# Four heads' scores in one phase, slope products as weight columns, row maxima written into their own bank, a new phase order

## The edit

Four edits come together. (1) `st` is a phase of four heads instead of two: it takes four banks at once, and the four strips' matmuls stand side by side; `mx` stays with two. There are 8 phases fewer in a step (148 for 156). (2) Slope times g is a third extra weight column (131, 12 and 259 columns), made in the setup; `scaled_g` goes, and `rounded_g` copies g of the four heads with one instruction. (3) `row_maxima` writes the masked scores over the bank that they came from, as f32, and no longer waits for its second last predecessor; one `picked` tile is left for the GATs. (4) `TURNS` is another order.

```diff
+AT_ONCE = {"mx": 2, "st": 4}
-TURNS = ("t2 b2 m2 t m b m b m b2 t m2 b m b2 m b m b3 m b a2 m a b2 m2 b a m s b a b2 a m b2 m2 s a2 s3 a m s a m s a b s a b a b "
-         "s b2 m b m b2 m3 a m b m2 s m2 a2 b m a m3 b2 a b m2 a2 m a3 m a2 m4 a m2 a m2 a m a b p2 m b3 m b2 p m3 a2 m a p a m "
-         "a m a p2 a p2 a3")
+TURNS = ("b2 t m3 t b m b m t b2 m t b3 m4 b4 m b a2 m b m b a m b a m b2 s b a2 b m b s m a s2 a2 s m s2 a s b2 a b a s b m b3 "
+         "m b m2 a2 m2 s b m a b m a b m a2 b2 m2 a2 m2 a m a m a m a2 m4 a2 m a b p2 m2 b2 m b2 m b p m a4 m2 p a m a p a2 p a "
+         "p a p")
...
-        V0, V3 = H0 + 3, F + 3
-        w0_sb = sb("w0_sb", [P, KF, H0 + 2])
+        V0, V3 = H0 + 4, F + 4
+        w0_sb = sb("w0_sb", [P, KF, H0 + 3])
...
-        picked = {s: sb("picked_" + s, [P, 2, N], BF16) for s in ("0", "10", "11", "b")}
+        picked = sb("picked", [P, 2, N], BF16)
...
-        PAIRS = range(HG // 2)
+        def heads_of(kind, p):
+            w = AT_ONCE[kind]
+            return range(w * p, w * p + w)
+        parts = {kind: range(HG // w) for kind, w in AT_ONCE.items()}
...
                 def scores(g, t, p):
-                    heads = (2 * p, 2 * p + 1)
+                    heads = heads_of("st", p)
...
-                act.activation(low_exp(idx, j), bank(("low", idx))[:], ACT.Exp, bias=scaled_g[:, idx, j:j + 1])\
+                act.activation(low_exp(idx, j), bank(("low", idx))[:], ACT.Exp, bias=f_and_g(idx)[2][:, j:j + 1])\
...
             dve.wait_ge(dots, N_DOTS)
+            dve.tensor_scalar(w0_sb[:, :, H0 + 2], w0_sb[:, :, H0 + 1], SLOPE_0, None, ALU.mult).then_inc(constants, 1)
+            dve.tensor_scalar(wo3_sb[:, :, F + 2], wo3_sb[:, :, F + 1], SLOPE_3, None, ALU.mult).then_inc(constants, 1)
+            dve.tensor_scalar(wa[:, :, 2 * H3:3 * H3], wa[:, :, H3:2 * H3], SLOPE_3, None, ALU.mult).then_inc(constants, 1)
+            dve.wait_ge(constants, NP_ + N_CONST - 2)
...
-            def shrunk_g(b, first, last):
-                s, slope = stream_and_slope(first)
-                for i in range(first, last):
-                    dve.tensor_scalar(scaled_g[:, i, :], f_and_g(i)[1], slope, None, ALU.mult)\
-                       .then_inc(sig.raised("scaled_g_" + s, i), 1)
-                    dve.tensor_copy(g_r[:, i, :], f_and_g(i)[1]).then_inc(sig.raised("g_r_" + s, first) if i == last - 1 else
-                                                                          sig.raised("g_part_" + s, i), 1)
+            def rounded_g(first, last, g):
+                s = stream_and_slope(first)[0]
+                dve.tensor_copy(g_r[:, first:last, :], g).then_inc(sig.raised("g_r_" + s, first), 1)
...
             def row_maxima(b, g, t, p):
-                for hh in (2 * p, 2 * p + 1):
-                    key, old = ("mx", g, t, hh), t * HG + hh - 2
-                    for count in highest(b, product_of(key), *([moved(("mx", g, old // HG, old % HG))] if old >= 0 else [])):
-                        dve.wait_ge(*count)
+                for hh in heads_of("mx", p):
+                    key = ("mx", g, t, hh)
+                    dve.wait_ge(*after(b, product_of(key)))
                     settled()
-                    dve.tensor_tensor_reduce(picked[f"1{g}"][:, hh % 2, :], bank(key)[:], edge_bias[:, t, :], 1.0, START_MAX,
+                    dve.tensor_tensor_reduce(bank(key)[:], bank(key)[:], edge_bias[:, t, :], 1.0, START_MAX,
                                              ALU.add, ALU.max, max_c[:, g, t, hh:hh + 1]).then_inc(emptied(key), 1)
```

More of the change, by code:

```diff
@@ L189, in gat_mix_program @@
         }
-        phases["mid"] += [("mx", 0, t, p) for t in range(T) for p in PAIRS] + [("mr", 0)]
-        phases["second"] = [("q", 1)] + [("mx", 1, t, p) for t in range(T) for p in PAIRS] + [("mr", 1)]
+        phases["mid"] += [("mx", 0, t, p) for t in range(T) for p in parts["mx"]] + [("mr", 0)]
+        phases["second"] = [("q", 1)] + [("mx", 1, t, p) for t in range(T) for p in parts["mx"]] + [("mr", 1)]
         for g in range(G1):
             for t in range(T):
-                phases["mid"] += [("st", g, t, p) for p in PAIRS] + ([("pv", g, t - 1)] if t else [])
+                phases["mid"] += [("st", g, t, p) for p in parts["st"]] + ([("pv", g, t - 1)] if t else [])
             phases["mid"] += [("pv", g, T - 1), ("on", g)]
@@ L360, in gat_mix_program @@
         N_DOTS = 2 * KF + 2 * H3 * KF + 2 * H3 * KF
-        N_CONST = 9
+        N_CONST = 12
         small_loads = []
@@ L621, in pre_stream @@
                         for k in range(KF):
-                            last = pe.matmul(bank(key)[:, i * (H0 + 2):(i + 1) * (H0 + 2)], x0_t[:, k, t * P:(t + 1) * P],
+                            last = pe.matmul(bank(key)[:, i * (H0 + 3):(i + 1) * (H0 + 3)], x0_t[:, k, t * P:(t + 1) * P],
                                              w0_sb[:, k, :], start=k == 0, stop=k == KF - 1)
@@ L683, in mid_stream @@
                 for t in range(T):
-                    for p in PAIRS:
+                    for p in parts["mx"]:
                         yield "mx", 0, t, p
@@ L746, in back_stream @@
                 for t in range(T):
-                    last = product3(bank("fg")[:, t * 2 * H3:(t + 1) * 2 * H3],
+                    last = product3(bank("fg")[:, t * 3 * H3:(t + 1) * 3 * H3],
                                     [lambda k, m=m: m[:, k, t * P:(t + 1) * P] for m in (xu_hi, xu_lo)],
@@ L776, in att_stream @@
                             for c in range(H3 * KF):
-                                last = pe.matmul(bank(key)[:, 0:F + 2], ht_all[:, c, t * P:(t + 1) * P], wo3_sb[:, c, :],
+                                last = pe.matmul(bank(key)[:, 0:F + 3], ht_all[:, c, t * P:(t + 1) * P], wo3_sb[:, c, :],
                                                  start=c == 0, stop=c == H3 * KF - 1)
@@ L928, in att_stream @@
                             yield "val", t
-                            drain(b, ("val", t), vals_b[:, H3 % 2, t, 1:V3], src=bank(("val", t))[:, 0:F + 2])
+                            drain(b, ("val", t), vals_b[:, H3 % 2, t, 1:V3], src=bank(("val", t))[:, 0:F + 3])
                 for m in range(KF):
```

48 lines of the change are left out of this document (23 added, 25 removed).

## The program it belongs to

```
x = layernorm(x + L0(x))   # one GAT head: softmax(leaky_relu(f_i + g_j, 0.2) + mask) @ h, beside h itself
x = layernorm(x + L1(x))   # 8 heads of 32: softmax(mask(q k^T / sqrt 32)) @ v, then Wo
x = layernorm(x + L2(x))   # degree * (x Wi + b) + adj @ (x Wj)
x = layernorm(x + L3(x))   # 4 GAT heads (slope 0.01) + elu, an output GAT + elu, a feed-forward, its own layernorm
```

## The kernel as it stood

| | |
|---|---|
| median of 3 runs | 3322.02 us (3321.67 to 3324.13) |
| the profiled execution | 3321.83 us, its span 3320.0 us |
| PE busy | 2850.9 us (86%) |
| DVE busy | 2056.8 us (62%) |
| ACT busy | 1230.9 us (37%) |
| POOL busy | 811.2 us (24%) |
| granted TensorE clock, mean | 0.947 |

### Profiler output for the unedited kernel

How to read it: one execution, slowest core, us unless ns; L and a number is a source line. 1 busy time by engine, 2 the same in 40 slices (tenths; PEclk the granted TensorE clock), 3 DMA queues, 4 the chain that set the end, 5 groups by cost and what they waited for, 6 DMA issues and landing times. The chain is left out here.

```text
span 3320.0 us, 47744 instructions
## 1 busy us (share of the span) xinstructions
PE 2850.9 (86%) x17559; PEld 2092.7 (63%) x17668; DVE 2056.8 (62%) x5644; ACT 1230.9 (37%) x2273; POOL 811.2 (24%) x640
## 2 busy tenths in 40 slices
PE   0779989898898989899898998989898898989876
PEld 0456666667666676676657666665766666676664
DVE  3447574766747576574857658485665848567453
ACT  0224334352433434343343434334243433424332
POOL 0112131412213132221313222131322213131221
PEclk9689999999999989989999999999999999989987
DMA  3000000000000000000000000000000000000000
GB/s 115 7 14 1 14 7 1 20 1 13 7 12 9 1 20 1 13 7 7 14 1 20 1 14 7 7 14 1 18 3 14 7 7 13 1 7 8 1 7 7
DMA packets 29764, 36.75 MB, mean 11 GB/s; under 512 B 2272, under 2 KB 23648, under 8 KB 29536
## 3 DMA queue, kind: packets, MB, share of 16 engines
q1 hardware_dynamic: 29536, 33.69, 3.2%
HBM read 25.30 MB, written 8.39 MB: 10 GB/s over the span
## 5 line engine op out<-in xcount | busy, mean ns | idle before, releaser
L465 POOL TENSOR_TENSOR exp_b<-exp_b,edge_t 128x512 int32<-128x512 int32 x320 | 433.8, 1363 | 1394.0 <-DVE exp_b L1057 1394.0
L580 PE MATMUL bank<-vals_b,exp_b 128*128 128x257 f32 x2560 | 632.9, 393 | 31.6 <-POOL exp_b L465 27.7
L580 PEld LDWEIGHTS bank<-vals_b,exp_b 128*128 128x128 f32 x2560 | 474.7, 193 | 158.9 <-POOL exp_b L465 51.5
L916 ACT ACTIVATE h_sb<-bank,rden_g_b 128x256 f32<-128x256 f32 x320 | 151.5, 474 | 719.1 <-DVE rden_g_b L1214 719.1
L1057 DVE TENSOR_TENSOR exp_b<-exp_b,low_b 128x512 f32<-128x512 f32 x320 | 294.0, 931 | 150.7 <-ACT low_b L832 150.3
L1070 DVE CUSTOM_DVE_ANT_0 picked<-bank,edge_bias 128x512 bf16<-128x512 f32 x512 | 327.2, 684 | 39.5 <-PE bank L598 39.1
L864 ACT ACTIVATE exp_a<-bank 128x512 f32<-128x512 f32 x512 | 277.0, 605 | 200.2 <-remote 122.6
L811 ACT ACTIVATE vals_b<-bank 128x512 f32<-128x512 f32 (+1 forms) x192 | 101.8, 545 | 536.2 <-PE bank L777 309.2
L1036 DVE CUSTOM_DVE_ANT_0 picked_b<-bank,edge_bias 128x512 bf16<-128x512 f32 x320 | 201.8, 686 | 102.4 <-PE bank L554 102.4
L649 PE MATMUL bank<-qk 32*128 32x512 f32 x1536 | 249.2, 428 | 16.9 <-ACT max_rows L811 12.2
L1114 DVE RECIPROCAL o_t<-bank 128x512 f32<-128x512 f32 x32 | 107.4, 3358 | 208.0 <-PE bank L672 208.0
(11 more groups left out here) (185 smaller groups left out, 5619.8 us busy)
## 6 DMA issues: line engine op xcount, KB each, us to landing
x_t<-in_x_t SPq DMA_DIRECT2D x16, 512.0 KB, 3.6
xa<-in_x SPq DMA_DIRECT2D x16, 512.0 KB, 3.8
out<-h_sb SPq DMA_DIRECT2D x16, 512.0 KB, 2.8
exp_b<-in_adj SPq DMA_DIRECT2D x1, 1024.0 KB, 7.0
edge_t<-in_adj_t SPq DMA_DIRECT2D x1, 1024.0 KB, 9.2
wo_sb<-in_L_gnn_W_out SPq DMA_DIRECT2D x1, 1024.0 KB, 11.7
ht_all<-in_L_gnn_a_heads SPq DMA_DIRECT2D x4, 256.0 KB, 8.7
exp_a<-in_L_gnn_W_heads SPq DMA_DIRECT2D x2, 512.0 KB, 4.2
```

Source lines behind the costliest of these rows:

```text
L465: pool.tensor_tensor(high_exp(idx, j).bitcast(I32), high_exp(idx, j).bitcast(I32), edge_t[:, j, :], ALU.mult)\
L580: last = pe.matmul(bank(key)[:, i * width:(i + 1) * width], high_exp(idx, c)[:, t * P:(t + 1) * P], vals[:, c, 0:width], start=c == 0, sto ...
```

## A guess before measuring

PE was taken to set the step, busy for 174.25 of 194.70 us. The sum 3321.8 - 153.6 - 3 + 2 - 50 + 29 + 16 = 3162 gave a forecast of 3160 us, range 3075 to 3290.

## Timing with the edit

Faster: a run takes 5.2% less time than it did.

The changed kernel takes 3148.36 us (median of four runs, 3147.05 to 3155.41) against 3322.21 (3321.67 to 3324.13): ratio 0.948, 95% interval 0.9464 to 0.9496. The forecast was 3160 in a range of 3075 to 3290. So 173.9 us went where 162 were expected.

A forecast was written before the change was run, and what follows sets the result against it.

The forecast's parts named there:

- Four strips: In the scores: four heads' matmuls side by side, a quad 2.12 us against 3.32 for two pairs, -153.6 us.
- The rival of two strips at a time: In the scores: four row strips pass in two rounds, a quad costs 3.04 us; 3278 us, chance 0.06.
- the 3196: In the scores: the skill's 3.07 times adds some 0.07 us to each of four sets; total near 3196.
- the rival of DVE in its own bank: Row maxima read from and written to one bank take 0.48 us more, PE waits for all: 3406 us, chance 0.08.
- (a): Last transposes: their wait of 1.29 us for the elu before them goes, -1.29 us a step.
- (c): Product of f and g: its 2.26 us wait for DVE goes, low halves of x coming first; -2.26 a step.
- (b): Second feed-forward product: of its 1.62 us wait for ACT about one drain is left, -0.8 us a step.
- (d): Layer 0's attention waits for the last mask, one POOL pass: +1.2 us a step.
- (e): The waits of 2.96 and 0.73 us before layer 1's transposes stay.
- (f): Head 3's attention gets less cover: PE waits 1.8 us a step where it was covered, +29 us.
- The clock's rival: Stretches at 1.2 GHz after or among removed waits run at 2.4: 4.35 us a step, 70 us, 3090; chance 0.13.
- The banks' rival: In the scores: quads take banks the quad before still fills, up to 1.95 us a quad; 3285 us, chance 0.12.

The follow-up runs named there:

- run 9: The changed kernel with maxima to small bf16 tiles again and slope times g made by tiny DVE instructions again, quads and new order kept: 3149.36 us.
- Run 3: The changed kernel with layer 1's row maxima written to small bf16 tiles in SBUF again and their wait back: 3146.87 us.
- run 1: The changed kernel with two score phases of two heads in place of each phase of four, new order kept: 3256.5 us.
- run 4: The changed kernel with the old order of phases, each quad at the place of its row tile's second pair: 3303.73 us.
- run 10: The changed kernel with the old order of phases, each quad at the place of its row tile's first pair: 3255.61 us.
- run 6: The changed kernel with the new order up to the rows of the first group's maxima and the old order with quads from there: 3232.86 us.
- run 12: The changed kernel with the scores for the maxima also by four heads, at the second pair's place: 3253.2 us.
- run 7: The changed kernel with the tail's scaling moved behind layer 1's transposes, and its second statistics and norm behind the queries: 3147.76 us.
- run 2: The changed kernel with each quad's 32-row matmuls issued for heads 0 and 1, then for 2 and 3: 3150.39 us.

## Afterwards

### Why the prediction was right, and which step failed

**The total and the path: right.** 3148 against 3160, a step of 184.4 against 184.5, PE busy for 164.4 against 165.

**Four strips: right.** A quad was put at 2.12 us and takes 2.00; the four mask matmuls were put at 1.00 and take 0.87. By that one spot a quad saves 1.32 us, 169 over all; by the table's seven steps 9.18 / 8 = 1.15, 147 over all. The forecast's 153.6 lies between, and the 12 us that the total is off cannot be put on one term more finely than these two counts agree. The rival of two strips at a time is out by this trace. A set of four takes (0.80 + 0.33) / 4 = 0.28 us, and one mask matmul alone 0.87 / 4 = 0.22: four for the time of 1.3. The Trainium skill's 3.07 times (TensorE: Matmul & The Clock Gate, Measured speedup vs the span model) says the same, and this trace agrees. What was wrong is the prediction's use of the figure: the set of two took 1.12 / 4 = 0.28 us as well, so the 0.07 us added to it, and the 3196 from that, counted twice what the pair's time already held.

**Slope column and maxima: right in effect, wrong in size.** Both were put at about nothing, and run 9 measures nothing. But "row maxima still near 685 ns" failed: 720 and 142 for the read. Run 3 shows that DVE's idle time hides it; the rival of DVE in its own bank, which decided from 0.32 us a maximum, had the right sign and 0.04 us of it. The wait before `g_r` was indeed taken over by the next instruction (562 ns, 575 before).

**The order's waits:** (a) and (c) went; (b) left 0.87 for 0.8; (d) came as 1.05 and 1.41, twice the 1.2; (e) stayed at 3.45; (f) is 1.19 for 1.8. Unforeseen were 1.74 at layer 3's first spread of f, 1.09 at the queries of layer 1's second group and 0.49 and 0.52 at head 0's attention; unforeseen too, the 1.84 that the old order had at head 1's spread of g, behind DVE's maxima, went. The net is what was forecast: idle 19.3 to 20.0 us a step, for 20.45 - 0.2 - 3.15 + 1.8 + 1 = 19.9.

**The step that failed: the quads' worth as a property of the quads.** The prediction puts -153.6 us "all of it on the engine that sets the step". Read with the new order first and the quads put into it, its terms hold. The order was put at -50 and is worth 62 (run 1, with edits 2 and 3, which run 9 puts at nothing). The quads were put at -153.6. From this go 29 for (f), which is their own cost although it stands under the order (13.1 us of cover where pairs made 16.7), and, if it is counted here, the 16 for what was not found. That is -109, where the changed kernel against run 1 gives -108. In the old order, for which the prediction has no number, the same quads bring 14 or 65 (runs 4 and 10), and the new order is then worth 155 or 107. So the sum holds for the two together; it is not a price list for the parts.

**Where the sum was lucky.** In the table's terms the forecast was 9.6 us a step from the scores, 0.5 from idle time and nothing from the rest. Measured are 9.2, 0.6, 1.5 gained in all else, and 0.8 lost in the scores for the maxima: 10.5 for 10.1. The last two were put at nothing, and the loss hides half of the gain.

**The clock's rival came true in part.** Time at 1.2 GHz fell from 14.9 to 10.3 us a step, at most 2.3 us a step gained, 37 us; the first feed-forward product alone gives 1.44 in the mean of seven steps (1.70 in the step shown). The stretch behind (e)'s wait stayed, as said against it (0.85 from 1532.7 to 1555.7).

**The banks' rival did not come true in the new order** (8.7 us in all ahead of the scores' products). It came true in part in the old one (55.4, 57.5 and 69.3 us in runs 4, 6 and 10), and run 12 shows its mechanism one phase kind over.

**What stays open.** Why the old order with quads has so much more time at 1.2 GHz, also behind a wait that the kernel before had at full clock; no run took the waits away one at a time. What bounds the stretch from layer 0's attention to the maxima is open too. Two strips at a time was never forced.

### What to carry to other kernels

Packing a matmul into free row strips is worth its full PE time only if the phases around it still have cover for what the shorter phase uncovers: price the packing and the order as one, and test each alone. When a wait is removed and comes back at the next product of the same engine with the same total, as in run 7, stop moving phases: read what that engine's list holds in the stretch, its own waits and lengthened instructions included, and make that shorter. And before packing one more phase kind, look at who empties its banks.

### What the runs showed of the hardware that was not expected

- Matmuls of 32 rows on free strips start ahead of earlier issued ones whose strip is busy: all four strips within 0.03 us, though issued two heads after two (run 2, 3150.39 against 3148.36 us).
- DVE writing the bank it reads: 720 ns for 685, and the read of the accumulator behind it 142 for 82; from one maximum's start to the next 0.65 us for 0.61 (run 3).
- The copy of `g_r` (16 strided elements a row) takes 1155 ns in the mean in the changed kernel and 175 in run 7, with the same instruction. In the first, two POOL sums (2.48 us together) begin just before it, and it ends within 0.1 us of the end of the first of them. In run 7 only a POOL instruction of 128x4 stands beside it, and two other small DVE instructions, beside POOL sums, are long instead (1.12 and 1.18 us). So the length does not come from the 16 elements; it goes with the POOL sum beside the copy, though no run took that sum away. POOL and DVE in the changed kernel, and the group in run 7:

```profile
1532.88 2.48 POOL L467 TENSOR_TENSOR xbb<-xb,beta_bc 128x512 f32<-128x512 f32 x2 [1.99 <-DVE h_sb L1254]
1532.96 1.22 DVE L1031 CAST g_r<-fg_b 128x16 fp32r<-128x16 f32 x1
...
L1031 DVE CAST g_r<-fg_b 128x16 fp32r<-128x16 f32 x16 | 2.8, 175 | 0.5
```
